# Last squares and late sums of a layer on VectorE, scales of its last pass loaded in the pass of three tiles

## The edit

The scales of pass 9 are loaded at the fourteenth slab of pass 7 (layers 0 and 2), no longer at the third slab of pass 8, behind the squares of pass 7. The squares of pass 9 are made by ScalarE in one piece of 128x512 and added by VectorE, between the next layer's first rows. From pass 6 of layer 0 and pass 5 of layer 1 on, VectorE adds the sums (before, GpSimd added those of passes 0 to 6); those of passes 5 and 6 stand in the next pass's loop over the slabs. In the switch VectorE prepares the first two slabs of pass 9 ahead of the sums of pass 7, and the third among them.

```diff
--- before.py
+++ after.py
@@ -134,13 +134,16 @@
 
 
 
+
 LAY = [[(E0[i] + k, u) for i in range(NPS) if PS[i].layer == layer for k, u in enumerate(UN[i])] for layer in range(2)]
 FIRST = {}
 for l_ in range(2):
     for h_ in range(2):
         es_ = [e for e, u in LAY[l_] if u.h == h_]
         FIRST[l_, h_] = (es_[0], es_[1])
-DVE_SUM = [E0[LAST[l_] - 2] for l_ in range(2)]
+SUM_BY_DVE = (6, 15)
+DVE_SUM = [E0[i] for i in SUM_BY_DVE]
+THREE = [E0[LAST[l_] - 2] for l_ in range(2)]
 
 SQ_N, SQ_BUF, SQ_PREV, C2_N, C_N, VC_N = {}, {}, {}, {}, {}, {}
 sq_last_ = {}
@@ -150,11 +153,14 @@
         if e_ == FIRST[l_, u_.h][0]:
             n1_ += 1
             SQ_N[e_, 0] = SQ_N[e_, 1] = n1_
+        elif e_ >= E0[LAST[l_]]:
+            n1_ += 1
+            SQ_N[e_, 0] = n1_
         else:
             for q_ in (0, 1):
                 n1_ += 1
                 SQ_N[e_, q_] = n1_
-                b_ = n2_ % 3 if e_ >= DVE_SUM[l_] else 0
+                b_ = n2_ % 3 if e_ >= THREE[l_] else 0
                 SQ_BUF[e_, q_], SQ_PREV[e_, q_] = b_, sq_last_.get(b_, 0)
                 n2_ += 1
                 C2_N[e_, q_] = sq_last_[b_] = n2_
@@ -270,7 +276,7 @@
     vMul, vPrep, gMul, gPrep = sem("vMul"), sem("vPrep"), sem("gMul"), sem("gPrep")
     tSlab, tTile = sem("tSlab"), sem("tTile")
     aM, vM, vEv = sem("aM"), sem("vM"), sem("vEv")
-    aSq, gC2, gC, vC = sem("aSq"), sem("gC2"), sem("gC"), sem("vC")
+    aSq, gC2, vC2, gC, vC = sem("aSq"), sem("gC2"), sem("vC2"), sem("gC"), sem("vC")
     tMean, aMc, vX = sem("tMean"), sem("aMc"), sem("vX")
     tVar, aVc, vMM, vV, vVe = sem("tVar"), sem("aVc"), sem("vMM"), sem("vV"), sem("vVe")
     vEps, aLn0, aIs, aLn, aIsd = sem("vEps"), sem("aLn0"), sem("aIs"), sem("aLn"), sem("aIsd")
@@ -378,6 +384,7 @@
                 slab_ready(s, G[LAST[0]][-1])
             else:
                 s.wait_ge(gC2, C2_ALL[0])
+                s.wait_ge(vC2, 2)
             for j in range(4):
                 s.dma_start(out=U[1 - h][32 * j:32 * (j + 1), :].rearrange("p (b c) -> p b c", b=4),
                             in_=bass.AP(bm_d, 256 * h, [[512, 32], [32 * 512, 4], [1, 256]])
@@ -433,11 +440,19 @@
                     a.wait_ge(tTr, 32)
                 a.activation(half(acc2, u.h), resT(u.ft, u.h), AF.Square).then_inc(aSq, 1)
                 return
+            if e >= E0[LAST[layer]]:
+                a.wait_ge(gC2, C2_ALL[layer])
+                if u.h:
+                    a.wait_ge(vC2, 2 * layer + 1)
+                a.activation(squ[:], resT(u.ft, u.h), AF.Square).then_inc(aSq, 1)
+                return
             for q in range(2):
                 if SQ_PREV[e, q]:
                     a.wait_ge(gC2, SQ_PREV[e, q])
                 if SQ_BUF[e, q]:
                     slab_ready(a, G[LAST[0] - 1][-1] if layer == 0 else G[LAST[1] - 4][-1])
+                    if layer:
+                        a.wait_ge(vC2, 2)
                 c0 = TOK * u.ft + 512 * u.h + 256 * q
                 a.activation(sq[SQ_BUF[e, q]], R[:, c0:c0 + 256], AF.Square).then_inc(aSq, 1)
 
@@ -514,6 +529,7 @@
                 slab_ready(g, G[i - 2][-1])
             elif i == AGAIN + 1:
                 g.wait_ge(gC2, C2_ALL[1])
+                g.wait_ge(vC2, 4)
             elif i >= AGAIN + 2:
                 slab_ready(g, G[LAST[1] if i == AGAIN + 2 else i - 2][-1])
             u = sz_slot(i)
@@ -580,13 +596,11 @@
             back = []
             if layer < 2 and 1 <= n < 8:
                 for k, u in enumerate(UN[i - 1]):
-                    back += [(E0[i - 1] + k, u, 0), (E0[i - 1] + k, u, None), (E0[i - 1] + k, u, 1)]
+                    summed = [] if i - 1 >= SUM_BY_DVE[layer] else [(E0[i - 1] + k, u, None)]
+                    back += [(E0[i - 1] + k, u, 0)] + summed + [(E0[i - 1] + k, u, 1)]
             if layer < 2 and n >= 8:
                 late = [(E0[i - 1] + k, u, c) for k, u in enumerate(UN[i - 1]) for c in (0, 1)]
-                if n == 8:
-                    turns = (late[:10], late[10:], [], [])
-                else:
-                    turns = (late, [], [(E0[i], UN[i][0], c) for c in (0, 1)], [])
+                turns = (late[:10], late[10:], [], []) if n == 8 else (late, [], [], [])
             for k, q in enumerate(G[i]):
                 if layer < 2 and n >= 8:
                     for e, u, c in turns[k]:
@@ -594,19 +608,18 @@
                 load(behind(q))
                 if i == 0 and k == HEAD:
                     load_sz(1)
-                if k == 2 and i and i + 1 < NPS and (PS[i + 1].layer == 0 or i > AGAIN):
+                if k == 2 and i and n < 8 and (layer == 0 or i > AGAIN):
                     load_sz(i + 1)
+                if k == 13 and n == 7 and layer != 1:
+                    load_sz(i + 2)
                 if back and k >= 2:
                     for e, u, c in back[2 * (k - 2):2 * (k - 1)]:
                         if c is None:
                             add_sum(layer, e, u)
                         else:
                             add_square(layer, e, u, c)
-            if layer < 2 and n == 9:
-                for c in (0, 1):
-                    add_square(layer, E0[i] + 1, UN[i][1], c)
-                if layer == 1:
-                    load_sz(AGAIN + 1)
+            if i == LAST[1]:
+                load_sz(AGAIN + 1)
 
 
     def pe_prog(t_):
@@ -680,6 +693,7 @@
 
         def mean_square(layer, h):
             t_.wait_ge(gC2, C2_ALL[layer - 1])
+            t_.wait_ge(vC2, 2 * layer)
             t_.wait_ge(aMc, 2 * layer)
             t_.matmul(bank(6 + h), ones[:], half(acc2, h), start=True, stop=True).then_inc(tVar, 1)
 
@@ -806,6 +820,12 @@
                 v.wait_ge(vC, VC_N[e] - 2)
             v.tensor_tensor(half(acc1, u.h), half(acc1, u.h), resT(u.ft, u.h), ALU.add).then_inc(vC, 1)
 
+        def add_square(layer, h):
+            e = E0[LAST[layer]] + h
+            v.wait_ge(aSq, SQ_N[e, 0])
+            v.wait_ge(gC2, C2_ALL[layer])
+            v.tensor_tensor(half(acc2, h), half(acc2, h), squ[:], ALU.add).then_inc(vC2, 1)
+
         def first_rows(layer, kt, h):
             v.wait_ge(aMc, 2 * (layer - 1) + h + 1)
             v.wait_ge(tTile, E0[LAST[layer - 1]] + 1 + h)
@@ -870,28 +890,30 @@
                     prep(G[i8][2])
                 if k == 3:
                     prep(G[i8][3])
-            if new < 3:
-                for k in range(6):
-                    add_sum(i7, k)
             prep(G[i9][0])
             prep(G[i9][1])
             evict(i8, 0)
-            if new < 3:
-                add_sum(i8, 0)
-            prep(G[i9][2])
-            evict(i8, 1)
-            if new < 3:
-                add_sum(i8, 1)
-            prep(G[i9][3])
             if new == 3:
+                prep(G[i9][2])
+                evict(i8, 1)
+                prep(G[i9][3])
                 evict(i9, 0)
                 evict(i9, 1)
                 return
+            for k in range(3):
+                add_sum(i7, k)
+            prep(G[i9][2])
+            for k in range(3, 6):
+                add_sum(i7, k)
+            add_sum(i8, 0)
+            evict(i8, 1)
+            prep(G[i9][3])
+            add_sum(i8, 1)
             first = G[i9 + 1]
+            evict(i9, 0)
+            add_sum(i9, 0)
             prep(first[0])
             prep(first[1])
-            evict(i9, 0)
-            add_sum(i9, 0)
             for kt in range(4):
                 first_rows(new, kt, 0)
             prep(first[2])
@@ -905,8 +927,11 @@
             prep(first[4])
             for kt in (8, 9):
                 first_rows(new, kt, 0)
+            add_square(layer, 0)
             for kt in range(2 * LEAD):
                 first_rows(new, kt, 1)
+                if kt == 6:
+                    add_square(layer, 1)
             prep(first[5])
             for k in range(LEAD, 16):
                 new_rows(new, 2 * k)
@@ -943,6 +968,8 @@
             if n:
                 for k in range(3, 16):
                     prep(G[i][k])
+                    if layer < 2 and i > SUM_BY_DVE[layer] and k - 3 < len(UN[i - 1]):
+                        add_sum(i - 1, k - 3)
                     if layer == 0 and m < 64:
                         mask_max(m)
                         m += 1
```

## The program it belongs to

```python
def reference(x, mask, weight, attn_bias, qweight, scales, zeros, ffn_bias):   # x: 4 x 2048 x 4096, f32
    def ln(x):                                    # eps = 1e-5, over the 4096 columns
        m = mean(x, -1); v = var(x, -1)
        return (x - m) / sqrt(v + eps)
    def ffn(x):                                   # 4096 x 4096, groups of 128 inputs
        w = (qweight * scales + zeros).reshape(O, I)
        return einsum('bsi,oi->bso', x, w) + ffn_bias
    def attn(x):                                  # blocks of 32 x 32 whose mask is all zero are dropped
        w = weight * block_mask
        return einsum('bsk,nk->bsn', x, w) + attn_bias
    x = x + 0.5 * ffn(ln(x))                      # layer 0
    x = x + attn(ln(x))                           # layer 1
    x = x + 0.5 * ffn(ln(x))                      # layer 2
    return x
```

## Where the time went without the edit

| what | us |
|---|---|
| time, median of 2 runs | 1483.21 (1480.31 to 1486.12) |
| the profiled execution's own time | 1483.25 |
| its span on the slowest core (core 5) | 1481.6 |
| spans of the eight cores | 1440.8 to 1481.6 |
| PE (TensorE) busy | 1374.4, 93% of the span |
| DVE (VectorE) busy | 965.7, 65% |
| POOL (GpSimd) busy | 630.3, 43% |
| ACT (ScalarE) busy | 211.3, 14% |
| GpSimd add of a square, 128x256 (L567, sq), mean | 0.934 |
| share of the chain that ended last: PE ps L646 | 74% |
| ... POOL acc L567 | 5% |
| ... DMA U<-szl (the scales' load) | 1% |

### Its profile

How to read it: one execution, slowest core, us unless ns; L and a number is a source line. 1 busy time by engine, 2 the same in 40 slices (tenths; PEclk the granted TensorE clock), 3 DMA queues, 4 the chain that set the end, 5 groups by cost and what they waited for, 6 DMA issues and landing times.

```text
span 1481.6 us, 20899 instructions; the slowest of 8 cores (1440.8 to 1481.6 us)
## 1 busy us (share of the span) xinstructions
PE 1374.4 (93%) x6704; PEld 639.5 (43%) x6704; DVE 965.7 (65%) x1220; ACT 211.3 (14%) x397; POOL 630.3 (43%) x785
## 2 busy tenths in 40 slices
PE   3799999999999679999999999983999999999997
PEld 2654444444444224444444444431444444444443
DVE  6857779887677568465555566589166466466554
ACT  5830221221222210011111111110000000000000
POOL 5424366557558451246546557649011111111120
PEclk9999999999999889999999999996999999999999
DMA  9859656656435225545545444630344344243432
GB/s 305 264 141 286 196 157 204 185 157 190 128 91 139 48 36 86 78 72 79 78 70 80 79 63 62 95 75 0 93 142 130 84 142 131 83 142 125 122 100 95
DMA packets 93131, 179.04 MB, mean 121 GB/s; under 512 B 10592, under 2 KB 24032, under 8 KB 93024
## 3 DMA queue, kind: packets, MB, share of 16 engines
q0 software_dynamic: 59184, 101.48, 32.2%
q1 hardware_dynamic: 33840, 76.23, 15.8%
HBM read 163.64 MB, written 21.10 MB: 125 GB/s over the span
## 4 chain that ended last, share of the span: by engine, by line
PE 77%; DVE 7%; issue 5%; POOL 5%; DMA 4%; ACT 1%; SPq 0%; DVEq 0%; POOLq 0%; ACTq 0%
PE ps L646 74%; POOL acc L567 5%; DMA ring<-wl 2%; DVE ps L791 1%; DVE ring L765 1%; PE ps L637 1%; DMA R<-x_in 1%; PE psT L621 1%; DVE xm L818 1%; DMA U<-szl 1%; DVE R L797 1%; DVE stats L846 1%; PE ps L684 1%; ACT rows L411 1%; POOL ring L533 0%
## 5 line engine op out<-in xcount | busy, mean ns | idle before, releaser
L646 PE MATMUL ps<-xm,ring 128*128 128x512 bf16 x6036 | 1313.8, 380 | 30.5 <-DVE ring L776 17.5
L646 PEld LDWEIGHTS ps<-xm,ring 128*128 128x128 bf16 x6036 | 590.0, 98 | 756.6 <-issue 57.0
L533 POOL DMA_DIRECT2D ring<-ql x253 | 137.0, 544 | 531.9 <-PE ps L646 466.2
L773 DVE TENSOR_TENSOR ring<-ring,U 128x1024 bf16<-128x1024 bf16 (+1 forms) x247 | 204.4, 827 | 239.6 <-DMA ring<-ql 218.6
L765 DVE TENSOR_TENSOR ring<-ring,U 128x1024 bf16<-128x1024 bf16 (+1 forms) x136 | 160.4, 1190 | 167.0 <-DMA ring<-wl 163.4
L567 POOL TENSOR_TENSOR acc<-acc,sq 128x256 f32<-128x256 f32 x222 | 207.4, 934 | 54.6 <-ACT sq L442 51.0
L776 DVE TENSOR_TENSOR ring<-ring,U 128x1024 bf16<-128x1024 bf16 (+1 forms) x247 | 198.9, 805 | 26.8 <-DVE ring L773 1.4
L442 ACT ACTIVATE sq<-R 128x256 f32<-128x256 f32 x222 | 92.4, 416 | 610.2 <-POOL acc L567 594.8
L533 POOL DMA_DIRECT2D ring<-wl x136 | 75.3, 555 | 190.9 <-PE ps L646 173.9
L558 POOL TENSOR_TENSOR acc<-acc,R 128x512 f32<-128x512 f32 x100 | 131.9, 1319 | 1.1
L797 DVE SCALAR_TENSOR_TENSOR R<-ps,bias,R 128x512 f32<-128x512 f32 x128 | 96.1, 751 | 13.7 <-DVE ps L791 0.5
(11 more groups left out here) (46 smaller groups left out, 272.5 us busy)
## 6 DMA issues: line engine op xcount, KB each, us to landing
ring<-ql POOLq DMA_DIRECT2D x192, 256.0 KB, 2.8
ring<-wl POOLq DMA_DIRECT2D x104, 256.0 KB, 4.5
R<-x_in SPq DMA_DIRECT2D x32, 512.0 KB, 20.4
R<-x_t SPq DMA_DIRECT2D x32, 512.0 KB, 4.3
mb<-mask SPq DMA_DIRECT2D x64, 256.0 KB, 3.3
y<-R SPq DMA_DIRECT2D x64, 256.0 KB, 2.0
ring<-ql POOLq DMA_DIRECT2D x61, 192.0 KB, 2.5
ring<-wl POOLq DMA_DIRECT2D x32, 192.0 KB, 3.6
```

Source lines behind the costliest of these rows:

```text
L533: g.dma_start(out=slabs[slot(q)][:, 0:n], in_=src[16 * PS[i].p + j, :, 0:n]).then_inc(sW[slot(q)], 16)
L646: return t_.matmul(bank(u.bank), weights(i, q, kk, u), xm[:, TOK * kt + 512 * u.h:TOK * kt + 512 * (u.h + 1)], start=start, stop=stop)
L773: v.tensor_tensor(w3, w3, bass.AP(U[u], 0, [[1024, 128], [0, kts], [1, c]]), ALU.mult).then_inc(vMul, 1)
```

## Timing with the edit

The edit saved 3.2% of the run time.

| | before | after |
|---|---|---|
| median, us | 1480.73 (10 runs) | 1431.82 (12 runs) |
| ratio, 95% interval | | 0.9678 [0.9659, 0.9698] |
| spans of the cores in the profiled execution, us | 1440.8 to 1481.6 | 1422.7 to 1429.5 |

The account below looks back on a forecast made before the run. TensorE was taken to set the end almost everywhere, so only its standstills at layer switches counted. On the slowest core 33 + 3 - 3 + 5.5 + 2 + 5.5 - 2, about 44 us, gave 1438 us, 8 in 10 between 1426 and 1453.

Parts of the forecast that it names:

- The square waits go, 33 us on the slowest core: Slowest core, layer switches: TensorE's two waits for sums of squares (33.1 us, one of them 25.4) should go, gaining 33 us.
- The matmuls at the lower clock behind these waits, 3 us: Behind the two waits for sums of squares: slow-clock matmuls should go too, gaining about 3 us.
- Four adds on VectorE hold back the matmuls, 3 us: VectorE's four new square adds between its rows, and the matmuls they hold back, should cost about 3 us.
- The 12.51 us wait for the scales shrinks to about 7 us, with 2 us of slow matmuls: First switch: wait of 12.51 us to about 7; 24 matmuls after it cost 7.51 us instead of 5.34.
- The end of layer 2 gives 5.5 us: End of the third layer: a 3.54 us wait and some 2 us of slow matmuls should go.
- Sums delay the fourth slab in the second switch, 2 us lost: Second switch: sums on VectorE should delay the fourth slab, adding 2 us.
- Every core would land at the same 1438 us: Core 2, 1448.8 us without the long square wait, should gain about 10 us; the slowest core should land there too, 1438.
- A slower end, 1495 us: Sums and slab work crowd VectorE, GpSimd squares fall behind its rows, slabs come later: 1495 us; slower by over 2%, 0.03.
- the likeliest case: The whole kernel's predicted time after the change: 1438 us.

## Review

### Why the prediction was right, and where its sizes were off

**The main cause.** Most of the gain is that GpSimd's last adds of squares no longer meet VectorE's unbroken rows (the new layer's normed activations, which VectorE writes for TensorE). Between two layers TensorE needs the sum of the squares; the first such switch is from layer 0 to 1, the second from layer 1 to 2. Before, on three of the eight cores (4, 5 and 7), one add of 128x256 in the second switch, which takes 0.74 us in the median (the mean of 0.93 us holds the long one too), lasted 32.65 or 32.66 us, and on core 5, the slowest of the profiled execution, another in the first switch 16.29 us, because VectorE wrote the rows without a pause. TensorE stood still for the sum, 25.4 us in the second switch and on core 5 also 7.65 us in the first, and the slowest core sets the time. Core 5 before shows the add of the first switch and the matmuls that take the sums in both:

```profile
530.39 16.29 POOL L567 TENSOR_TENSOR acc<-acc,squ 128x256 f32<-128x256 f32 x1 [4.58 <-ACT squ L442]
...
547.79 3.75 PE L684 MATMUL ps<-acc,ones 128*128 128x512 f32 x4 [7.65 <-POOL acc L567]
...
1036.98 3.75 PE L684 MATMUL ps<-acc,ones 128*128 128x512 f32 x4 [25.41 <-POOL acc L567]
```

With these squares alone moved to VectorE the kernel took 1450.82 us, ratio 0.9822, which is 26 us of the 48 us gained. With the rest of the change but the squares left on GpSimd, the executions lay between 1441.38 and 1468.42 us, and the long add was in the trace of the one that was profiled. That VectorE's rows are what holds the add is shown by a kernel that differs from the one before by a single wait of VectorE: a long add then ends 0.59 us after VectorE stops, and the time falls from 1478.05 to 1451.67 us by that alone.

Which cores are hit is not fixed: in the traces it was 4, 5 and 7 of the kernel before, 1, 2 and 3 of the one with the single wait, and 0 and 1 of the one with the squares left on GpSimd. In six executions of the kernel before that ran beside the experiments, the slowest core was 0, 1 or 3, at 1473.2 to 1477.7 us of span, and cores 4 to 7 stayed between 1441.6 and 1450.6. That long adds made those cores slow is not shown, as there is no trace of them.

Behind that stand the last pass's scales, which VectorE needs before it can prepare that pass's slabs (blocks of weights) for TensorE. With the squares moved and the scales loaded early, but the rest as before, the ratio was 0.9713, so the earlier load is worth 0.0109 of 1478 us, some 16 us. The late sums on VectorE with the new order of slab work make the remaining step to 0.9678, some 5 us; the two intervals, [0.9693, 0.9733] and [0.9659, 0.9698], overlap slightly, so this last size is rough. It fits core 5, where this step took TensorE's waits for the last sums ahead of the mean from 3.0 to 0.5 us and those for slabs from 13.2 to 11.1 us.

**Point by point.**

- *The square waits go, 33 us on the slowest core.* Right: the line of waits for the squares is gone on all cores.
- *The matmuls at the lower clock behind these waits, 3 us.* Right in kind, too small. After its long wait TensorE's granted clock was 0.50 in the stretch from 1036 to 1041 us, the 1.2 GHz level, and the four matmuls of ones, which sum across the partitions, took 3.75 us; after the change they take 1.88 us, in both switches. That alone is 2 x 1.87 = 3.7 us; with the weights' matmuls that follow, set one against one with those after the change, it is 2.9 and 2.4 us, 5.3 in all.
- *Four adds on VectorE hold back the matmuls, 3 us.* Too large. The adds take 0.69 us each, between rows that TensorE hardly waits for (0.8 us in all on core 5, 0.4 before): from the second mean's matmul to the squares' matmul, the second switch took 991.00 - 979.53 = 11.47 us on core 5 after, and 999.26 - 987.50 = 11.76 us on core 0 before, which had no long add there.
- *The 12.51 us wait for the scales shrinks to about 7 us, with 2 us of slow matmuls.* Right in kind, too small. The waits for slabs of the last pass in the first switch went from 13.9 to 5.3 us on core 5, 8.6 us where 5.5 was put down. The 2 us of slow matmuls did not come: TensorE still idles twice there, and 24 matmuls after it still take 6.89 us, against 5.34 at full clock. Instead a wait of 1.1 us for the last sum ahead of the mean went, which the prediction had at nothing. The mean's first matmul began 8.2 us earlier (520.2 to 512.0), although the transposes of the input ended 1.9 us later in this execution (80.8 and 82.7); counted from them it is 10.0 us, against the 7.5 of the prediction.
- *The end of layer 2 gives 5.5 us.* Right: core 0 gained 10.8 us up to the second sum of squares and 16.2 us in all, so 5.4 us behind it.
- *Sums delay the fourth slab in the second switch, 2 us lost.* Wrong sign. The waits for slabs there went from 3.0 to 1.7 us: with two slabs prepared ahead of the sums, two of three waits vanished and the one that is left did not grow (1.67 and 1.70).
- *Every core would land at the same 1438 us.* Right in kind, since the spread fell to 6.8 us, at 1431.82 us. A core without a long add was to gain about 10 us (the terms named for it add up to 8); the five such cores gained 16.2 to 23.4 us, and core 2, which the prediction named, 22.0. Part of that spread is the input: its transposes ended 2.4 us later after than before on core 0, and 2.8 us earlier on core 2. Counted from there the two gained 18.6 and 19.2 us.
- *A slower end, 1495 us: the remaining GpSimd squares fall behind VectorE's rows on all cores.* It did not come. On core 5 GpSimd's last add of a square in the second switch now ends at 968.87 us, 5.1 us before the first row at 974.01, and no such add takes over 1.26 us on any core.

So the sum for core 5 was 44 us and 54.3 us came, 56 counted from the end of the input's transposes, and the time was 6 us below the likeliest case. The mechanism was right. The step that was mis-sized most is what VectorE's new work costs: 3 us for the adds and 2 us for the delayed slab were taken off, where the adds cost 1 us at most in TensorE's waits and the slabs' waits shrank by 1.3 us. VectorE's added time fell where TensorE still had rows and slabs in hand, so that hardly anything waited for it. The rest is the first switch up to the mean, 2.5 us too small, the slow matmuls behind the square waits, 2.3 us too small, and the shorter waits for the other sums ahead of the means, 1.3 us, put at nothing. Nearly all these errors have the same sign, so they did not cancel; the time lay inside the range because the range reached 12 us below the likeliest case.

The Trainium skill bears on the mechanism: its page "SBUF — State Buffer" says in "Who interferes with whom" that a VectorE instruction with two SBUF inputs contends with a GpSimd instruction that reads SBUF. In "SBUF: two separate sides" the same page of the Trainium skill says that whichever of the two starts first holds the shared ports for the whole instruction. The rows have two such inputs (R and acc), and the contention agrees with the traces; but the wait here was not for one instruction, as these sentences would lead one to expect, but for all that VectorE had in a row, 32.66 us. That it is these ports that are held is the page's statement; the runs show only that the add ends 0.6 us after the first gap between VectorE's instructions.

### What to carry to other kernels

- When the slowest core of several equal ones is far behind, compare the same wait on a quick core first: here the cost was a collision that hit only some cores, and its price is that of the slowest.
- Do not leave the last, awaited piece of a reduction on GpSimd while VectorE runs a long unbroken series on SBUF; give it to the engine that runs the series, or put one wait into the series. Here the first brought 1478.05 to 1450.82 us, the wait alone to 1451.67 us.
- A load that a stage needs belongs ahead of unrelated work in the queue that issues it: taking the scales out from behind additions was worth some 16 us here.

### What the runs showed of the hardware

A held add did not get in between VectorE's instructions. In the profile of before, core 5's add began 2.63 us after the first of 16 short rows and lasted through them and 22 long ones. On core 0 of the same execution it also began 2.63 us after that row (987.16 and 989.79), and was through in 1.05 us. Core 0 before:

```profile
987.16 10.78 DVE L813 TENSOR_TENSOR xm<-R,acc 128x512 bf16<-128x512 f32 x16
...
989.79 1.05 POOL L567 TENSOR_TENSOR acc<-acc,sq 128x256 f32<-128x256 f32 x1 [6.10 <-ACT sq L442]
990.99 0.99 POOL L567 TENSOR_TENSOR acc<-acc,squ 128x256 f32<-128x256 f32 x1
```

There VectorE paid instead: its 16 rows took 10.78 us, and 9.72 us where the add was held; two of the rows took 1.22 and 1.21 us, the others 0.67 to 0.69 us. What decides between the two at the same distance was not tried and stays open. The held adds all ended as long after VectorE's first gap: on core 5 before, the rows end at 1009.42 + 25.07 = 1034.49 us and the add at 1002.41 + 32.66 = 1035.07 us, 0.58 us later; in the kernel with one wait more it was 0.59 us, and so it is, at 0.58 or 0.59 us, for all ten held adds in the traces (7.68 to 32.66 us long).

The gap need not be long. While an add was held, each of VectorE's instructions began 0.08 to 0.10 us before the one ahead of it ended; on core 5 before, VectorE's next instruction began 0.10 us after the last row's end, and that was enough. Whether such a gap inside the series would free the add as well was not tried; the wait that was tried left one of 1.6 us.
